# Moving two small operations to VectorE, the key transposes to the odd steps, and a store ahead of the loads, in a cross-attention loop

### What is the reference?

```python
kv_r = _apply_rope(kv_c, sin_k[None], cos_k[None])          # 64 x 257 x 128
scores = jnp.einsum('bhsr,bhlr->bhsl', q_r, k_r)
attn = jax.nn.softmax(scores, axis=-1)                      # over 257 keys
ctx_c = jnp.einsum('bhsl,bld->bhsd', attn, kv_r)
ctx_lat = jnp.einsum('bhsd,hkd->bhsk', ctx_c, w_kc_kv)
ctx = ctx_lat.transpose(0, 2, 1, 3).reshape(Bv, Sv, H * K)
x = x + ctx @ Wo.T
```

### Which lines change?

- The ends are written by VectorE, between the peaks and the rest of the step, and no longer by GpSimd, which waited for the normalised weights.
- The keys of batch b are transposed and rounded in half 1 of b, not in half 0; their low parts are made by VectorE in half 0 of batch b + 1, between the peaks and the normalisation, not at the end of half 0 of b. The mix of batch b still stands in half 0 of b + 1.
- On SyncE the store of a batch's ends goes ahead of the loads of the next keys, and the read back stands behind those and ahead of the load of the queries. The wait for the mix that was taken is dropped there.
- Two statistics operations of the finished rows stand one or two steps later.

```diff
@@ -815,12 +815,14 @@
 
         @block.sync
         def _(sp):
+            def store_ends(i, u):
+                b, v = BT * i + u, u % 2
+                sp.wait_ge(ended, 2 * b + 2)
+                sp.dma_start(ends_dram[bass.ds(b, 1)].rearrange("b p c -> p (b c)"), ends[:, v]).then_inc(ends_stored[v], 16)
+
             def spread_ends(i, u):
                 b, v = BT * i + u, u % 2
                 at = bass.ds(b, 1)
-                wait(sp, mix_taken, b - 1)
-                sp.wait_ge(ended, 2 * b + 2)
-                sp.dma_start(ends_dram[at].rearrange("b p c -> p (b c)"), ends[:, v]).then_inc(ends_stored[v], 16)
                 sp.wait_ge(ends_stored[v], 32 * i + 16 * (u // 2) + 16)
                 sp.dma_start(ends_spread[:, v], ends_dram[at].rearrange("b p c -> b (p c)").to_broadcast([P, P * CH])).then_inc(ends_back[v], 16)
 
@@ -828,15 +830,15 @@
                 for u in range(BT):
                     b = BT * i + u
                     if known(i, 1):
+                        store_ends(i - 1, u)
                         wait(sp, rotated_, b - BT + 1)
                         crossing.load(sp, b, u)
+                        spread_ends(i - 1, u)
                     if isinstance(b, int) and b < 2:
                         continue
                     wait(sp, scored, 2 * (b - BT) + 2)
                     sp.dma_start(q[u][:, 0:(H - 2) * S], q_in[bass.ds(b, 1), :, 0:(H - 2) * S].rearrange("b d x -> d (b x)")).then_inc(q_loaded[u], 16)
                     sp.dma_start(q[u][:, (H - 2) * S:], staged[:, bass.ds(b, 1)].rearrange("p b x -> p (b x)")).then_inc(q_loaded[u], 16)
-                    if known(i, 1):
-                        spread_ends(i - 1, u)
                 if isinstance(i, int) and i == TILES - 1:
                     for u in range(BT):
                         sp.wait_ge(q_loaded[u], queries_in(u, i))
@@ -847,6 +849,7 @@
             in_tiles(sp, tile)
             holo.load(sp, holo_loaded)
             for u in range(BT):
+                store_ends(TILES - 1, u)
                 spread_ends(TILES - 1, u)
             sp.wait_ge(x_loaded, 16 * TILES)
 
@@ -866,13 +869,6 @@
                 nc.gpsimd.tensor_tensor(kv_t[u], part[:, 0], part[:, 1], ALU.add).then_inc(rotated_, 1)
                 pool.wait_ge(rotated_, b + 1)
 
-            def keep_ends(n, i, u, half):
-                pool.wait_ge(normed, n + 1)
-                v = u % 2
-                if half == 0:
-                    wait(pool, ends_stored[v], 32 * i + 16 * (u // 2))
-                nc.gpsimd.tensor_tensor(ends[:, v, 2 * half:2 * half + 2], e[:, half, :, END], inverse[:, half], ALU.mult).then_inc(ended, 1)
-
             def split_mixed(b, u, w):
                 pool.wait_ge(mix_rounded, b + 1)
                 nc.gpsimd.tensor_tensor(mixed[1][:, w, :, u], whole[:, u % 2].rearrange("p (h s) -> p h s", h=H),
@@ -882,9 +878,8 @@
 
             def tile(i, w):
                 for j in range(STEPS):
-                    n, u, half = STEPS * i + j, j // 2, j % 2
+                    u, half = j // 2, j % 2
                     b = BT * i + u
-                    keep_ends(n, i, u, half)
                     if half == 0 and not (isinstance(b, int) and b + 2 >= B):
                         rotate(b + 2, (u + 2) % BT, i + (u + 2) // BT)
                     if half == 1 and (u or known(i, 1)):
@@ -905,6 +900,12 @@
                 nc.vector.reciprocal(inverse[:, v], total[:, v]).then_inc(dve_chained, 1)
                 dve.wait_ge(dve_chained, n + 1)
                 nc.vector.tensor_tensor(e[:, v, :, 0:END], e[:, v, :, 0:END], inverse[:, v].unsqueeze(2).to_broadcast([P, 2, END]), ALU.mult).then_inc(normed, 1)
+
+            def keep_ends(n, i, u, half):
+                v = u % 2
+                if half == 0:
+                    wait(dve, ends_stored[v], 32 * i + 16 * (u // 2))
+                nc.vector.tensor_tensor(ends[:, v, 2 * half:2 * half + 2], e[:, half, :, END], inverse[:, half], ALU.mult).then_inc(ended, 1)
 
             def split_turned(n, u, half):
                 dve.wait_ge(et_rounded, n + 1)
@@ -946,21 +947,23 @@
                     more = not (isinstance(n, int) and n == PAIRS - 1)
                     if more:
                         find_peak(n + 1, 1 - half)
+                    keep_ends(n, i, u, half)
+                    if half == 0 and (u or known(i, 1)):
+                        split_kv(b - 1, (u - 1) % BT)
                     if half == 1 and (u or known(i, 1)):
                         add_end(i - (u == 0), (u - 1) % BT)
                     if more:
                         normalise(n + 1, 1 - half)
                     split_turned(n, u, half)
-                    if half == 0:
-                        split_kv(b, u)
                     if j == 2 and known(i, 2):
                         add_out(i - 2)
-                    if j == 4 and known(i, 2):
+                    if j == 6 and known(i, 2):
                         keep_moments(i - 2)
 
             find_peak(0, 0)
             normalise(0, 0)
             in_tiles(dve, tile)
+            split_kv(B - 1, BT - 1)
 
             dve.wait_ge(holo_loaded, 80)
             dve.wait_ge(scored, 2 * B)
@@ -1030,11 +1033,11 @@
                     if not (isinstance(n, int) and n == PAIRS - 1):
                         exponential(n + 1, 1 - half)
                     round_turned(n, b, u, half)
-                    if half == 0:
+                    if half == 1:
                         round_kv(b, u)
                     if half == 1 and (u or known(i, 1)):
                         round_mixed(b - 1, (u - 1) % BT, i if u else i - 1, w if u else 1 - w)
-                    if j == 3 and known(i, 2):
+                    if j == 4 and known(i, 2):
                         square_row(i - 2)
 
             nc.scalar.activation(scratch[:, 0:1], ident[:, 0:1], ACT.Exp).then_inc(warmed, 1)
```

### What did one profiled run look like?

The page is one execution under the profiler, slowest core; times in us unless marked ns, Lnnn a source line. Parts: engine busy times, 40 slices in busy tenths (PEclk is TensorE's granted clock), DMA queues, the critical chain, the costliest instruction groups (busy, mean ns, idle before and its releaser), DMA issues. The chain is left out here.

```text
span 1601.4 us, 26509 instructions
## 1 busy us (share of the span) xinstructions
PE 1485.5 (93%) x8136; PEld 1123.1 (70%) x8136; DVE 1139.9 (71%) x1820; ACT 811.1 (51%) x1739; POOL 541.8 (34%) x594
## 2 busy tenths in 40 slices
PE   4799999999978999999999977999898899999997
PEld 3577777777746777777777766888443478787876
DVE  6888777887648788788788853777687735556466
ACT  4566565666545555555555543555211355554554
POOL 4244333442025554544545513221351202222021
PEclk9899999999989999999999988999898899999999
DMA  4223334243565444544544514000244100000000
GB/s 152 68 81 111 105 110 119 75 122 95 182 219 126 119 119 105 125 111 106 129 107 108 139 21 172 0 0 0 84 174 158 45 1 1 27 1 26 0 27 27
DMA packets 140917, 140.05 MB, mean 87 GB/s; under 512 B 84150, under 2 KB 111926, under 8 KB 139708
## 3 DMA queue, kind: packets, MB, share of 16 engines
q1 hardware_dynamic: 140284, 138.54, 30.0%
q10 hardware_dynamic: 576, 0.81, 0.2%
HBM read 109.88 MB, written 27.39 MB: 86 GB/s over the span
## 5 line engine op out<-in xcount | busy, mean ns | idle before, releaser
L997 ACT ACTIVATE c_e<-c_sc_ps,c_peak 128x257 f32<-128x257 f32 x256 | 119.6, 473 | 219.4 <-DVE c_peak L900 219.4
L878 POOL TENSOR_TENSOR c_mixed_low<-c_whole,c_mixed_high 128x512 fp32r<-128x512 f32 x64 | 81.9, 1279 | 211.0 <-ACT c_mixed_high L1017 211.0
L77 DVE TENSOR_TENSOR b_rot_parts_low<-b_rot,b_rot_parts_high 128x1536 fp32r<-128x1536 f32 x64 | 136.0, 2125 | 21.9 <-ACT b_rot_parts_high L541 21.9
L278 POOL TENSOR_TENSOR b_turned_raw<-b_turn_part 128x384 f32<-128x384 f32 x32 | 70.1, 2190 | 166.2 <-DVE b_key_parts_low L77 165.0
L1571 PE MATMUL f_ps<-f_right,f_left 128*128 128x512 f32 x256 | 115.7, 613 | 8.4 <-ACT f_raw L1614 6.1
L70 PE MATMUL c_out_ps<-c_shared_high,c_mixed_high 128*128 128x512 f32 x256 | 112.2, 438 | 11.1 <-issue 10.1
L324 DVE TENSOR_TENSOR b_rot<-b_w_qr,b_angle 128x1536 f32<-128x1536 f32 x64 | 119.2, 1862 | 0.2
L70 PE MATMUL b_ps<-c_shared_high,b_wq_parts_high 128*128 128x512 f32 x256 | 108.5, 424 | 6.5 <-DVE c_shared_low L77 6.5
L70 PE MATMUL e_mm_ps<-folded_high,e_h_t_high 128*128 128x512 f32 x256 | 106.4, 416 | 5.7 <-DVE e_h_t_low L77 5.6
L541 ACT ACTIVATE b_rot_parts_high<-b_rot 128x1536 fp32r<-128x1536 f32 x64 | 95.3, 1489 | 24.5 <-PE b_ps L72 17.0
L274 POOL TENSOR_TENSOR b_turn_part<-b_early,b_centre 128x384 f32<-128x384 f32 x64 | 82.1, 1303 | 72.2 <-DMA b_early<-early 70.5
(11 more groups left out here) (232 smaller groups left out, 3903.8 us busy)
## 6 DMA issues: line engine op xcount, KB each, us to landing
c_ends_spread<-end_weights SPq DMA_DIRECT2D x64, 256.0 KB, 4.3
carried_queries<-x SPq DMA_DIRECT2D x7, 2048.0 KB, 11.3
b_early<-early SPq DMA_DIRECT2D x15, 640.0 KB, 4.0
f_left<-ent_in SPq DMA_DIRECT2D x16, 512.0 KB, 5.4
f_right<-ent_out SPq DMA_DIRECT2D x16, 512.0 KB, 6.5
c_q_first<-carried_queries SPq DMA_DIRECT2D x32, 224.0 KB, 3.3
c_q<-carried_queries SPq DMA_DIRECT2D x32, 224.0 KB, 3.2
b_late<-late SPq DMA_DIRECT2D x16, 320.0 KB, 3.8
```

The costliest lines, as they stand in the source:

```text
L77: return nc.vector.tensor_tensor(low, value, high.bitcast(F32), ALU.subtract)
L878: nc.gpsimd.tensor_tensor(mixed[1][:, w, :, u], whole[:, u % 2].rearrange("p (h s) -> p h s", h=H), mixed[0][:, w, :, u].bitcast(F32), ALU ...
L997: last = nc.scalar.activation(e[:, v, c], sc_ps[:, 2 * v + c, 0:L], ACT.Exp, bias=peak[:, v, c:c + 1], accum_out=total[:, v, c:c + 1])
```

### How long did it take before?

| what | value |
|---|---|
| time, three runs | 1601.59, 1603.32, 1603.51 us (median 1603.32) |
| the profiled execution | 1603.56 us, span 1601.4 us, granted clock 0.972 |
| busy over the span | TensorE 93%, VectorE 71%, ScalarE 51%, GpSimd 34% |
| the cross-attention loop | from about 466 to 936 us of the span |
| 500 to 860 us of it (granted clock 1.00) | TensorE 351.01 us busy, VectorE 290.43, ScalarE 192.64, GpSimd 183.87 |
| VectorE's wait for the exponentials ahead of the reciprocal, same window | 53.4 us in 49 waits, longest 1.1 us: in half 0 only |
| the spread of the ends (256 KB) | 4.3 us (median) from issue to landing |
| starts of the score matmuls from 699.73 us on | 699.73, 703.61, 707.00, 710.87, 714.70, 718.86, 722.26, 726.13, 729.52 us |

### What happened to the run time?

Change in run time: +0.74%.

| | before | after |
|---|---|---|
| median | 1602.94 us (1601.59 to 1603.51, 4 runs) | 1614.61 us (1613.21 to 1616.25, 4 runs) |
| ratio | | 1.0074, 95% interval 1.0057 to 1.0092 |
| the profiled execution, its span | 1603.56 us, 1601.4 us | 1615.86 us, 1614.1 us |
| first to last score of the loop | 460.78 to 930.57: 469.8 us | 460.29 to 945.60: 485.3 us |
| from its first to its eighteenth score (17 steps) | 60.2 us | 65.8 us |

The kernel is 11.7 us slower. The last four rows are distances between starts of score matmuls in the two timelines. They split the loop's 15.5 us into 5.5 at its start, some 4 in the middle (13 tiles of 0.25 and small rests) and 5.9 at its end. In this pair of executions 2.8 us of the 15.5 were made up outside the loop: 0.5 ahead of it and 2.3 behind it.

The account below looks back on a forecast made before the run. The prediction took TensorE to bound the loop, with VectorE close behind. From 1603.3 us it took off 8 us for removed stalls and added 11 us for new waits, giving 1606 us, range 1594 to 1619.

Parts of the forecast that it names:

- The stall per tile that should vanish: First projected head of a tile: TensorE's 0.41 us wait for VectorE's row sum goes; 0.55 us back, 14 times.
- The mix now waits for low parts made in its own step: Half 0: mix held by keys' low parts ending 2.22 us after scores' start, weight load exposed some 0.1 us.
- The ends delay the weights' low parts in half 1: Half 1: ends on VectorE (0.15 us) delay the low parts next transposes need; 3.39 to 3.64 us.
- The sum for the middle of the loop: Whole loop: 8 us gained at tile stalls, 11 us lost (8 to 15), 0.25 us per batch over 60 batches.
- The late spread of the ends: Spread issued later, behind the key loads, reaches VectorE late; up to 0.3 us per batch more.

### Why was the prediction right in direction and range, and where it missed?

The prediction was 1606 us, slower, with 1594 to 1619; 1614.6 us were measured, so a loss of 11.7 us where 2.7 were forecast. **The main cause of the loss is that VectorE writes the last key's weights, the ends, directly ahead of the keys' low parts, and TensorE's mix in the same step waits for those low parts.** Exchanging just these two neighbouring instructions took the changed kernel from 1614.6 to 1606.9 us, 7.7 of the lost 11.7; a tile in the middle went from 30.04 to 29.57 us, below the 29.79 of before. The second cause is SyncE's new order, which costs one long step in the last tile: with the old order put back alone the changed kernel took 1611.1 us, a gain of 3.5 us whose size is rough.

- **The stall per tile that should vanish** (VectorE's row sum holding the first projected head, and the late step behind it; 0.7 us per tile, of which 0.55 were expected back). Right, a little too much: the two steps held 0.73 us above their neighbours before and 0.30 after, so 0.43 came back, near 6 us over the tiles and not 8. The wait for the row sum itself is gone. The step that is still 0.30 longer (4.12 us, where the other half 0 steps take 3.82) is the one in which the ends are held longest: they start at 692.83 us, the low parts 0.45 us behind them (0.15 in the tile's other half 0 steps), and TensorE loads no weights for 0.49 us until the mix's first load at 693.76.
- **The mix now waits for low parts made in its own step.** Right, and to within some hundredths: 2.22 us were forecast from the scores' start to the end of the low parts, and 2.24 us are measured (706.32 to 708.56). Half 0 was to be 3.88 us and half 1 3.64; they are 3.82 and 3.61.
- **The ends delay the weights' low parts in half 1.** Wrong place. In half 1 the next operation starts only 0.06 to 0.07 us behind the ends in most steps, and the transposes no longer wait. Half 1 is as long with GpSimd still writing the ends (3.62 us with the keys moved alone), so its growth from 3.39 us comes with the key transposes that moved there. The cost of the ends lies in half 0, where the sum held their 0.14 us as one small term beside the move of the keys. It is the term that decides: the keys moved without the ends gave 3.66 us for half 0 and 1603.3 us, no loss at all; the ends moved without the keys left half 0 at 3.87 us. Only both together give 3.82 and 3.61 us.
- **The sum for the middle of the loop**: 11 lost less 8 gained, 3 us. Measured 30.04 against 29.79 us per tile, 3.3 us over 13 tiles. Each of the two terms was near too: half 0 and half 1 together grew by 0.17 us, 10 us over 60 batches, against the 6 gained. The method held for the stretch from which its rows were taken; that 11 was the middle of 8 to 15 is in part luck.
- **The step that failed is that this stretch was taken for the whole loop.** At the start, where no projected heads cover the mix, the ends last up to 0.66 us, since GpSimd's subtraction begins only 0.6 us ahead of them, and the low parts wait; the first 17 steps took 65.8 us instead of 60.2. With the two instructions exchanged they took 61.4 us. Part of the loss there goes with the clock: in the changed kernel's profile it was 0.81 between 470 and 510 us, and matmuls of 0.40 us took 0.63 where it was at its lower level. With SyncE's old order put back, and the ends still ahead of the low parts, it was 0.96 and the steps took 63.4 us; in the exchanged kernel it was 0.95. So at a like clock the order of the two instructions is worth 2.0 us there, and the other 2.4 us of the changed kernel came with its lower clock. Whether the waits bring the clock down isn't shown by one profile of each.
- **The late spread of the ends** was named as a worse case, at up to 0.3 us per batch. In the middle VectorE never waits for it. It comes late once: the queries of the last batch are now loaded behind the read back, the five loads for the next stage wait for them (922.9 us, where with the old order they began at 918.4), and the 2 KB store of the ends then stands behind 1.4 MB in the queue. 5.15 us passed before its read back could be issued, VectorE idled 4.08 us and the step took 9.95 us. With the old order it took 4.19 us. The Trainium skill's page "DMA: Bandwidth & Descriptors" (section "Queues, rings and completion order") says that each DMA engine takes the descriptors of a queue in order; the trace fits, with 1.4 us to land for this store in the loop and up to 5.1 us behind the loads.

Putting it together: about 7.7 us for the ends ahead of the low parts and 3.5 us for SyncE's order are 11.2 of the 11.7 us. That the two add up is a reading, since no kernel with both edits was run. The forecast's 3 us in the middle were met; what it left out is 5.5 us in the first steps and 5.9 in one step of the last tile, of which about 3 us did not reach the whole time. That the range still held 1614.6 is owed to its width, for neither of these two losses was in the sum.

### What carries over to other kernels?

A small instruction on an engine with idle time is free only if nothing behind it is waited for: put the product that another engine needs first, and the small work behind it. When a producer is moved into the same step as its consumer, read the distance from one to the other in the middle of the loop and in its first and last turns, where the work that covered it is missing and other transfers share the queue. Here the keys moved alone cost nothing and all the rest alone 3.3 us, but together they cost 11.7, so the parts of a change should be timed alone and together.

### What did the runs show of the hardware?

An operation of VectorE on 128x2 values takes 0.15 us in most places. Started while a GpSimd operation runs, it lasts until that operation is over: it was started at 708.00, 488.02 and 692.83 us and was over at 708.23, 488.68 and 693.36, when GpSimd's subtraction begun before it was over (708.21, 488.67, 693.34).

```profile
692.07 1.27 POOL L874 TENSOR_TENSOR c_mixed_low<-c_whole,c_mixed_high 128x512 fp32r<-128x512 f32 x1 [4.02 <-ACT c_mixed_high L1020]
...
692.83 0.53 DVE L908 TENSOR_TENSOR c_ends<-c_e,c_inverse 128x2 f32<-128x2 f32 x1
...
693.28 0.41 DVE L77 TENSOR_TENSOR c_kv_low<-c_kv_ps,c_kv_high 128x256 fp32r<-128x256 f32 x1
...
693.76 0.19 PEld L70 LDWEIGHTS c_mix_ps<-c_e_t_high,c_kv_high 128*128 128x128 f32 x1 [0.49 <-issue]
```

The same holds for the whole loop of the changed kernel: of its 128 operations on the ends, 62 started while a GpSimd operation had more than 0.13 us to run, lasted 0.17 to 0.66 us and were over at most 0.03 us behind it; the other 66 lasted 0.14 or 0.15 us.

The Trainium skill's page "SBUF — State Buffer" (section "Who interferes with whom") states the rule: a VectorE instruction with two SBUF inputs and a GpSimd instruction that reads SBUF share a port, and the one issued second is blocked until the first is done. The trace agrees to 0.02 us in the three places above. Ahead of the keys' low parts such an instruction passes the rest of GpSimd's operation on to them, and through them to TensorE: they start 0.15 us behind it at 708.00, 0.45 us at 692.83 and 0.59 us at 488.02.

Before, GpSimd did this work itself in 0.19 us, in its own order behind the subtraction, where no compute engine was seen to wait for it.
